# State-space block and path-choosing FFN on eight cores: the last steps in another order, with ten zero products placed anew

**Trace summary.** The page is one execution under the profiler, slowest core; times in us unless marked ns, Lnnn a source line. Parts: engine busy times, 40 slices in busy tenths (PEclk is TensorE's granted clock), DMA queues, the critical chain, the costliest instruction groups (busy, mean ns, idle before and its releaser), DMA issues.

```text
span 176.2 us, 2627 instructions; the slowest of 8 cores (173.4 to 176.2 us)
## 1 busy us (share of the span) xinstructions
PE 133.8 (76%) x784; PEld 79.6 (45%) x784; DVE 132.6 (75%) x237; ACT 130.5 (74%) x296; POOL 124.0 (70%) x101
## 2 busy tenths in 40 slices
PE   6799974959943399759497757997498898787670
PEld 2145862546531165428164521672173575546440
DVE  5176289593677998878999693999999969986323
ACT  2515798995998768998697999358896649968922
POOL 0308623689199999999999999999998938621000
PEclk9999999656999559975879955599956799999965
DMA  5700737589949797019896000367100001001010
GB/s 50 235 4 5 178 66 135 203 185 207 212 103 217 190 182 163 7 28 165 188 222 151 0 5 9 95 112 115 49 0 0 4 0 30 0 6 31 14 32 15
DMA packets 10000, 15.91 MB, mean 90 GB/s; under 512 B 2561, under 2 KB 7297, under 8 KB 9986
## 3 DMA queue, kind: packets, MB, share of 16 engines
q1 hardware_dynamic: 9986, 15.75, 40.5%
HBM read 13.15 MB, written 2.59 MB: 89 GB/s over the span
## 4 chain that ended last, share of the span: by engine, by line
POOL 43%; issue 22%; ACT 10%; PE 9%; DVE 7%; DMA 6%; SPq 1%; POOLq 0%; DVEq 0%
POOL yc L1090 27%; POOL st L1069 12%; DMA head<-in_head 3%; DMA bc_rep<-bc_rows 2%; PE bank L502 2%; DVE st L1232 2%; ACT dec L896 2%; POOL duv L1101 1%; POOL w1m L1144 1%; DVE st L1204 1%; PE dec L725 1%; PE by_bank L564 1%; DVE hn L1172 1%; POOL x1b L1150 1%; DMA bc_rows<-xd 1%
## 5 line engine op out<-in xcount | busy, mean ns | idle before, releaser
L1090 POOL TENSOR_TENSOR yc<-st,bc_rep 128x992 f32<-128x992 f32 (+2 forms) x39 | 70.0, 1804 | 13.3 <-DVE st L1232 13.3
L1232 DVE TENSOR_TENSOR_SCAN st<-dec,st 128x996 f32<-128x996 f32 (+2 forms) x40 | 73.7, 1858 | 5.4 <-ACT dec L896 5.3
L896 ACT ACTIVATE dec<-dt_rep,head 128x248 f32<-128x248 f32 (+2 forms) x156 | 59.4, 423 | 9.4 <-DVE st L1232 9.1
L1069 POOL TENSOR_TENSOR st<-du_rep,bc_rep 128x992 f32<-128x992 f32 (+2 forms) x18 | 35.6, 1979 | 0.0
L596 PE MATMUL by_bank<-yc,mid 128*32 128x248 f32 (+2 forms) x320 | 25.9, 405 | 11.2 <-POOL yc L1090 11.2
L1215 DVE TENSOR_TENSOR st<-du_rep,by_bank 128x992 f32<-128x992 f32 (+2 forms) x18 | 18.2, 1009 | 5.8 <-PE by_bank L580 5.8
L502 PE MATMUL bank<-ht,wcx 128*128 128x248 f32 (+1 forms) x64 | 17.7, 434 | 2.0 <-ACT zs L844 2.0
L596 PEld LDWEIGHTS by_bank<-yc,mid 128*32 128x32 f32 x320 | 7.3, 116 | 23.4 <-POOL yc L1090 16.3
L502 PEld LDWEIGHTS bank<-ht,wcx 128*128 128x128 f32 x64 | 13.3, 234 | 6.6 <-ACT zs L844 2.6
L905 ACT ACTIVATE rs<-mv,eps 128x2 f32<-128x2 f32 (+2 forms) x14 | 4.1, 295 | 10.8 <-DVE mv L1165 6.4
L614 PE MATMUL bank<-tail,zs 128*128 128x128 f32 (+1 forms) x36 | 8.8, 398 | 0.0
(11 more groups left out here) (172 smaller groups left out, 238.3 us busy)
## 6 DMA issues: line engine op xcount, KB each, us to landing
dt_rep<-dt_rows SPq DMA_DIRECT2D x24, 124.0 KB, 4.1
du_rep<-du_rows SPq DMA_DIRECT2D x24, 124.0 KB, 4.7
bc_rep<-bc_rows SPq DMA_DIRECT2D x12, 186.0 KB, 4.6
tail<-in_tail SPq DMA_DIRECT2D x1, 800.0 KB, 5.5
dt_rows<-dtv SPq DMA_DIRECT2D x6, 124.0 KB, 2.7
du_rows<-duv SPq DMA_DIRECT2D x6, 124.0 KB, 2.5
bc_rep<-bc_rows SPq DMA_DIRECT2D x4, 156.0 KB, 3.7
dt_rep<-dt_rows SPq DMA_DIRECT2D x8, 62.0 KB, 3.0
```

Of the source, the lines that this page charges most:

```text
L896: last = activate(cols[:, j, 1:], times[:, j, :], ACT.Exp, scale=a_cols[:, J * k + j, n:n + 1])
L1069: tt(segments(s)[:, :, 1:], replicas(du_rep, c)[:, :, k, :], bc_of(c)[:, 0, n, :].unsqueeze(1).broadcast_to([P, J, CH[c]]), ALU.mult).then ...
L1090: tt(products_of(s), segments(s)[:, :, 1:], bc_of(c)[:, 1, n, :].unsqueeze(1).broadcast_to([P, J, CH[c]]), ALU.mult).then_inc(cmul_done, 1)
L1232: nc.vector.tensor_tensor_scan(states, dec[s % 2][:, 0:size], states, 0.0, ALU.mult, ALU.add).then_inc(scan_done, 1)
```

**Old kernel.**

| what | value |
|---|---|
| median of three runs | 178.61 us (176.79 to 179.43) |
| the profiled execution, its own time | 177.94 us |
| its span on the slowest core (core 7) | 176.2 us; the eight cores 173.4 to 176.2 |
| busy: TensorE, VectorE, ScalarE, GpSimd | 133.8, 132.6, 130.5, 124.0 us |
| last scan, VectorE | 154.87 to 156.07 us |
| last product with C, VectorE | 156.10 to 156.78 us |
| last normalisation, VectorE | 173.73 to 174.08 us |
| granted TensorE clock, 145 to 165 us | 1.00 |
| granted clock, 165 to 170 and 170 to 176.2 us | 0.91 and 0.50 |
| busy in 165 to 170 us: TensorE, VectorE, ScalarE, GpSimd | 3.02, 1.62, 3.15, 0.00 us of 5.00 |

**Computes.**

```python
def mamba(x):                         # x: 1024 tokens x 128, one sequence per core
    h = layernorm(x, w, b)
    x_, z = split(h @ in_proj.T)      # 256 channels each
    u = silu(causal_conv(x_, 4 taps) + conv_b)
    dt, B, C = split(u @ x_proj.T)    # 64, 16, 16
    dt = softplus(dt @ dt_proj.T + bias)
    for t in tokens:                  # h: 256 x 16 states
        h = exp(dt[t] * A) * h + (dt[t] * u[t]) * B[t]
        y[t] = (h * C[t]).sum(states)
    return (y + u * D) * silu(z) @ out_proj.T + x

def ffn(x):                           # 9 paths of 128 -> 32 -> 128, one is chosen for each token
    m = k0 * x[t-1] + k1 * x[t] + k2 * x[t+1]
    hidden = m @ W1[p] + b1[p]
    y = hidden @ W2[p] + b2[p]
    idx = argmax(tanh(m @ Wo1 + bo1) @ Wo2 + bo2)
    return layernorm(x + y[idx]) * gamma + beta

x = layernorm(x + mamba(x))           # norm 0 is inside mamba, this is norm 1
out = layernorm(x + ffn(x))           # norm 2 is inside ffn, this is norm 3
```

**Modification.** It reorders the steps behind the last scan, by new numbers in the tables and a few new functions:

- TensorE: the first half of the last output projection is issued before the last sums. The third group's masks come after the last sum. Its second layer is cut into three pieces (tile 0; the small last part; tile 1), and the last group's hidden layer into two halves, of which the first stands behind tile 1 and the second behind the choice's product. The last group's small hidden layer and its scores stand between those pieces.
- VectorE: the last product with C, the gate and the statistics of norm 1 come before the third group's masking. It takes over the copy of the last transposed x1 and norm 3 of the second group. The third group's norms 2 and 3 come after the last group's choice; its norm 2 comes before the last group's masking, and its norm 3 statistics behind it.
- ScalarE: the table load for tanh stands right behind the last root of norm 1. The last group's hidden values go to the space of `dt_rep` and not to `hid`, so that they needn't wait until the third group's second layer has read `hid`.
- Ten zero products before (4 + 4 + 2) and ten after (3 + 4 + 3), at other places.

```diff
 FFNS = [c for c in range(NC) if FFN_TILES[c]]
+ACT_NORM3 = (FFNS[0], FFNS[-2])
...
 PAST = dict(X1B=7, GATE0=-5, GATE1=2, OUT0=2, OUT=2, STAT1=5, ROOT1=5, NORM1=6, X1T=4, MIX=6, HB=11, HA=13,
             HA_ACT=14, SCORES=13, CHOOSE=14, CHOICE=15, CHOICE8=16, KEEP=17, DVE_KEEP=18, SECOND0=20, SECOND=20,
-            STAT2=24, ROOT2=25, NORM2=26, ROOT3=37, NORM3=39, OUT3=38, X1T_ACT=6, MIX_ACT=9)
+            STAT2=24, ROOT2=25, NORM2=26, STAT3=26, ROOT3=37, NORM3=39, OUT3=38, X1T_ACT=6, MIX_ACT=9)
+
+MIDDLE = dict(PAST, ROOT3=32, NORM3=39, OUT3=40)
 NEAR = dict(X1B=10, GATE0=-6, GATE1=2, OUT0=2, OUT=3, STAT1=5, ROOT1=5, NORM1=7, X1T=4, MIX=10, HB=11, HA=12,
-            HA_ACT=13, SCORES=13, CHOOSE=13, CHOICE=14, CHOICE8=14, KEEP=17, DVE_KEEP=17, SECOND0=19, SECOND=19,
-            STAT2=23, ROOT2=25, NORM2=26, ROOT3=32, NORM3=27, OUT3=33, X1T_ACT=8, MIX_ACT=10)
-LAST = dict(X1B=9, GATE0=-7, GATE1=1, OUT0=2, OUT=2, STAT1=3, ROOT1=1, NORM1=6, X1T=14, TABLE=14, HB=15, HA=19,
-            HA_ACT=29, SCORES=17, CHOOSE=17, CHOICE=22, CHOICE8=29, KEEP=23, DVE_KEEP=19, SECOND0=15, SECOND=39,
-            STAT2=20, ROOT2=30, NORM2=26, ROOT3=36, NORM3=27, OUT3=26, X1T_ACT=6)
+            HA_ACT=13, SCORES=13, CHOOSE=13, CHOICE=14, CHOICE8=14, KEEP=18, DVE_KEEP=19, KEEP_MB=21, SECOND0=19,
+            SECOND=21, SECOND_MB=23, SECOND_LAST=25, STAT2=25, ROOT2=27, NORM2=26, STAT3=28, ROOT3=29, NORM3=30, OUT3=31,
+            X1T_ACT=8, MIX_ACT=10)
+LAST = dict(X1B=9, GATE0=-7, GATE1=1, OUT0=-3, OUT=2, STAT1=2, ROOT1=1, NORM1=4, X1T=4, TABLE=3, X1T_DVE=6, HB=6,
+            SCORES=8, CHOOSE=8, HA=9, CHOICE=10, HA1=10, KEEP=11, HA_ACT=12, CHOICE8=12, DVE_KEEP=11, SECOND0=12,
+            SECOND=13, STAT2=15, ROOT2=16, NORM2=17, STAT3=17, ROOT3=18, NORM3=19, OUT3=20)
 FIRST_B = 4
 LATE = 4
 STEPS = UNITS + 1 + max(*LAST.values(), max(NEAR.values()) - 2 * W) // 2
-LASTBANK = dict(out=6, HB=5, HA0=5, scores=2, choice=2, MA0=4, MB=2, Y=3)
+LASTBANK = dict(out=6, HB=5, HA0=6, scores=2, choice=2, MA0=4, MB=2, Y=3)
...
+        def hid_of(c):
+
+            return hid if c < NC - 1 else dt_rep[:, (NC - 2) % 2, 0:2 * P].rearrange("p (k t) -> p k t", k=BLK)
+
+        def hid8_of(c):
+            return hid8 if c < NC - 1 else dt_rep[:, (NC - 2) % 2, 2 * P:3 * P]
...
+                elif b == 6:
+                    pe.wait_ge(dve_prod, dve_made(UNITS - 1))
...
+            def hidden_half(c, k):
+
+                if k == 0:
+                    take("HA0", c)
+                last = hidden_block(blocks_of("HA0", c, (0, 1))[:, k, :], c, slice(k * P, (k + 1) * P))
+                if k == BLK - 1:
+                    last.then_inc(full_sem("HA0", c), 1)
...
                     mm(bank[:, i * PATHS:(i + 1) * PATHS], ones[PW:PW + 1, :], bo2[PW:PW + 1, :], start=i == 0, stop=False)
-                if c == NC - 1:
-                    keep_busy(4, bank_of("MA0", c))
...
+            def second_tile(c, i):
+
+                bank = bank_of("Y", c)
+                pe.wait_ge(*freed("MA0", c))
+                for k in range(BLK):
+                    last = mm(bank[:, i * DM:(i + 1) * DM], hid[:, k, i * P:(i + 1) * P], w2[:, k, :],
+                              start=False, stop=i == 1 and k == BLK - 1)
+                if i == 1:
+                    last.then_inc(full_sem("Y", c), 1)
+
+            def second_small(c):
+
+                bank = bank_of("Y", c)
+                pe.wait_ge(*freed("MB", c))
+                pe.wait_ge(*freed("choice", c))
+                for i in range(2):
+                    mm(bank[:, i * DM:(i + 1) * DM], hid8[0:PW + PATHS, i * P:(i + 1) * P], w2[0:PW + PATHS, 2, :],
+                       start=False, stop=False)
...
+                if q == 2 * UNITS:
+                    keep_busy(3, bank_of("MA0", FFNS[-2])[:, :])
...
                             masks(c)
                         if q == past(c, "SECOND0"):
                             second_first(c)
+                            if c == FFNS[-2]:
+                                keep_busy(4, bank_of("MA0", NC - 1))
+                            if c == FFNS[-1]:
+                                keep_busy(3, bank_of("x1t", NC - 1)[:, :])
                         if q == past(c, "SECOND"):
-                            second(c)
+                            if c == FFNS[-2]:
+                                second_tile(c, 0)
+                            else:
+                                second(c)
+                        if c == FFNS[-2] and q == past(c, "SECOND_MB"):
+                            second_small(c)
+                        if c == FFNS[-2] and q == past(c, "SECOND_LAST"):
+                            second_tile(c, 1)
                         if q == past(c, "CHOICE"):
-                            if c == FFNS[-2]:
-                                pe.wait_ge(dve_prod, dve_made(UNITS - 1))
-                                keep_busy(4, b_bank)
                             choice(c)
-                            if c == FFNS[-1]:
-                                keep_busy(2, bank_of("MA0", c))
                         if q == past(c, "SCORES"):
                             scores(c)
                         if q == past(c, "HB"):
                             hidden_last(c)
                         if q == past(c, "HA"):
-                            hidden(c)
+                            if c == FFNS[-1]:
+                                hidden_half(c, 0)
+                            else:
+                                hidden(c)
+                        if c == FFNS[-1] and q == past(c, "HA1"):
+                            hidden_half(c, 1)
                         if c < NC - 1 and q == past(c, "MIX"):
                             mix_tokens(c)
...
             def copy_last_hidden(c):
                 act.wait_ge(*full("HB", c))
-                if c > FFNS[0]:
-                    act.wait_ge(*full("Y", c - 1))
                 cols = slice(0, width(c))
                 bank = bank_of("HB", c)
                 activate(tanh_t[PW:2 * PW, cols], bank[PW:2 * PW, cols], ACT.Tanh, bias=b1[PW:2 * PW, 2:3]
                          ).then_inc(tanh_done, 1)
-                activate(hid8[0:PW, cols], bank[0:PW, cols], ACT.Identity, bias=b1[0:PW, 2:3]
+                if FFNS[0] < c < NC - 1:
+                    act.wait_ge(*full("Y", c - 1))
+                activate(hid8_of(c)[0:PW, cols], bank[0:PW, cols], ACT.Identity, bias=b1[0:PW, 2:3]
                          ).then_inc(free_sem("HB", c), 1)
...
-                        if q == past(c, "OUT3") and c < NC - 1:
+                        if q == past(c, "OUT3") and c in ACT_NORM3:
                             norm3(c)
...
-                    if q == past(c, "X1T_ACT"):
+                    if c < NC - 1 and q == past(c, "X1T_ACT"):
                         copy_x1t(c)
...
+            def copy_last_x1t():
+                c = NC - 1
+                dve.wait_ge(*full("x1t", c))
+                a, b = OUT_TILES[c]
+                nc.vector.tensor_copy(x1t[:, 1 + P * a:1 + P * b], bank_of("x1t", c)[:, 0:P * (b - a)]
+                                      ).then_inc(free_sem("x1t", c), 1)
...
                 for c in range(NC):
                     if c in FFNS:
                         if q == past(c, "NORM3"):
-                            if c == NC - 1:
+                            if c in ACT_NORM3:
+                                negative_means(c)
+                            else:
                                 norm3(c)
-                            else:
-                                negative_means(c)
                         if q == past(c, "NORM2"):
                             norm2(c)
+                        if q == past(c, "STAT3"):
+                            norm3_statistics(c)
                         if q == past(c, "STAT2"):
                             norm2_statistics(c)
                         if q == past(c, "DVE_KEEP"):
                             keep_chosen(c)
+                            if c != FFNS[-2]:
+                                keep_small(c)
+                        if c == FFNS[-2] and q == past(c, "KEEP_MB"):
+                            keep_small(c)
                         if q == past(c, "CHOOSE"):
                             choose(c)
+                    if c == NC - 1 and q == past(c, "X1T_DVE"):
+                        copy_last_x1t()
                     if q == past(c, "NORM1"):
```

More of the change, by code:

```diff
@@ L90, in past @@
 def past(c, name):
-    return 2 * W * (c + 1) + (PAST, NEAR, LAST)[max(0, c - NC + 3)][name]
+    return 2 * W * (c + 1) + (PAST, MIDDLE, NEAR, LAST)[max(0, c - NC + 4)][name]
 def parts(c, name):
@@ L713, in second @@
                         for k in ks:
-                            mm(cols[i], hid[:, k, i * P:(i + 1) * P], w2[:, k, :], start=False, stop=False)
+                            mm(cols[i], hid_of(c)[:, k, i * P:(i + 1) * P], w2[:, k, :], start=False, stop=False)
                 pe.wait_ge(*freed("MB", c))
@@ L717, in second @@
```

(23 more changed lines are left out.)

**Estimate beforehand.** After the last scan no engine is full; one chain of small steps across VectorE, ScalarE and TensorE, plus fixed engine orders, sets the end. Rebuilt from the gate on, it gave 2.2 us off 178.61: 176.4 us, range 174.4 to 178.1.

**Effect.** New time over old: 1.010, so slower.

The changed kernel takes 179.91 us (median of four runs, 179.22 to 181.08) against 178.24 for the kernel before (one more run of it than above): 1.010 times, 95% interval 1.0055 to 1.0145. It is slower, not faster.

The account below looks back on a forecast made before the run.

Parts of the forecast that it names:

- Gate and sum ahead of the third group's masking: Front of the chain after the last scan: gate starts near 157.3 instead of 157.65; about 0.2 us survives.
- The copy of the transposed x1, moved to VectorE: After norm 1: free of ScalarE's three normalisations, x1t is there near 160.75 and not 161.82; 1.1 us gained.
- Tanh and the table load: After x1t: with the table loaded earlier, tanh starts near 161.9 in place of 163.55; 1.6 us gained in all.
- the choice: Last group's choice on VectorE: ends near 164.3 instead of 167.24, 3 us early, though not all of this lasts.
- the third group's norm 2 ahead of the last masking: On VectorE: statistics and two passes (0.62 us each) precede the last masking, put at 166.3 to 166.7 against 168.66.
- the 2.2 forecast: Whole chain after the last scan: the summed gain, 2.2 us off 178.61, with 1.4 to 3.5 plausible.
- the strongest way to slower: TensorE at half clock from the transpose on: some 4 us of queued products double, giving 180.3 us; no chance of its own.
- the 3%: Chance given to the changed kernel being slower by over 2%.

**Why the prediction was wrong.**

The forecast was 176.4 us with a range of 174.4 to 178.1; measured were 179.91 us, 1.0% above the kernel before. (The gain of 1.4 to 3.5 us that the forecast called plausible gives 175.1 to 177.2; its range was wider.) The main cause is the place of the last transpose in TensorE's queue, together with a clock that falls to half on some cores. The transpose stands behind the third group's x1 products, which need a bank that the third group's small masking frees, and behind four zero products. With the transpose put ahead of the x1 products, and the zero products where they wait for nothing, the kernel took 176.82 us, 0.7% less than before (ratio 0.993, 0.9883 to 0.9978). Half clock stretches the delay of the transpose behind x1 from 1.8 to 3.1 us, and in the profiled execution the slowest core, which is the metric, is one at half clock. On cores at full clock the change did shorten the *tail*, the time from the start of the last product with C to the start of the last normalisation: from 17.3 to 17.6 us down to 16.3 to 16.4. On the three cores at half clock it is 19.5 to 19.6.

Point by point, in us behind the start of the last product with C, on a core that kept full clock (before: core 7, which lost it 13 us into the tail):

| step | before | forecast | measured |
|---|---|---|---|
| gate starts | 1.55 | 1.2 | 1.2 |
| norm 1 starts | 3.5 | 3.3 | 3.25 |
| x1t is there (its copy ends) | 5.7 | 4.65 | 6.05 |
| tanh starts | 7.45 | 5.8 | 7.0 |
| choice is made | 11.1 | 8.2 | 9.2 |
| last masking starts | 12.6 | 10.2 to 10.6 | 11.3 |
| Y is read | 15.0 | 12.4 to 12.9 | 13.7 |
| last normalisation starts | 17.6 | 15.4 | 16.4 |

1. **Gate and sum ahead of the third group's masking: right at full clock.** Gate and norm 1 came where they were forecast. On the three cores at half clock norm 1 came 1.0 us later than that.
2. **The copy of the transposed x1, moved to VectorE, "is free once the transpose is done", so x1t is there near 4.65: this step failed.** The copy itself was set free from ScalarE's three normalisations, as forecast, but the transpose was late, which the forecast put at nothing: it started 1.8 us after x1 was there at full clock, and 3.1 us at half (0.34 in the kernel before). The forecast has no term for the x1 products and the four zero products that stand ahead of the transpose in TensorE's queue, nor for their wait. The x1 products take over a bank, and the last job of that bank ends with the small masking, which this same change put behind norm 1 on VectorE. The error made here is 1.4 us, and some 1.0 us of it stays to the end of the table: what stands behind it took about the time that the forecast gave it. Without the four zero products the transpose still started 0.9 us (full clock) and 1.4 us (half clock) after x1; ahead of both, 0.15.
3. **Tanh and the table load, the choice, the third group's norm 2 ahead of the last masking: right in their lengths**, each 0.7 to 1.3 us late for the reason of point 2. At full clock the tail did shrink, by 1.2 us for the 2.2 forecast.
4. **The clock: left out of the range, and it was a common case.** The forecast named TensorE at half clock from the transpose on as the strongest way to slower and gave 180.3 us for it, near the 179.91 measured. That is above the top of its range (178.1), and it had no chance of its own: the 3% stood for slower by over 2%, which 180.3 is not. The figure is close in part by luck, since the clock fell on another stretch: ahead of the tail, with full clock back 9 to 10 us into it. The clock fell on five of eight cores in the profiled execution, on three of them ahead of the tail, and those three have tails of 19.5 to 19.6 for 16.3. In the trace that the forecast went by, six of eight cores came to the tail at full clock, with four zero products ahead of the third group's choice; the change makes them three and moves them 1.1 us later, measured from the last product with C. With only that done to the kernel before, the clock fell on all eight cores and their tails grew from 17.5 to 19.2. The time grew by no clear amount (ratio 1.0035, 0.9992 to 1.0079), though the mean span of the slowest core went from 175.8 to 177.2 us.
5. **Which of the two is the cause.** With the moved zero products and the output projection put back as before, and the rest of the queue left as changed, the clock held into the tail on five of eight cores, then fell within or behind TensorE's wait of 1.9 us, and the time stayed at 1.0097 times (1.0041 to 1.0153). With the transpose put ahead of the x1 products and the early fall left, the time was 0.993 times. With both done it was 0.9932 times (0.9889 to 0.9975). So putting the transpose first turns the loss into a gain whether the early fall is there or not, and undoing the early fall alone doesn't. How many cores lose the clock was counted in one execution of each kernel. The clock sets how much the queue costs: at half clock the zero products, x1 products and transpose take 1.6 to 1.9 times as long (1.91 for 1.03, 1.22 for 0.71, 0.42 for 0.27 us), and the tail of the changed order grows by 3.2 us, that with the transpose first by 1.6. Not tried: the zero products moved with the transpose left in its place, the small masking put back ahead of norm 1, and how the number of zero products, their place and the earlier output projection each change the odds of a fall.

The Trainium skill ("TensorE: Matmul & The Clock Gate", section "What's actually happening") says that the clock is gated by how busy TensorE has been recently, with the low rate as the default state. The trace agrees on one core of the changed kernel with its zero products and output projection put back as before, where the queue waits: TensorE busy for 0.45 of 2.00 us, then 0.71 and 0.50 of the clock. It doesn't follow every time: on three cores of the changed kernel the same wait of 1.9 us passed at full clock. Where the clock falls ahead of the tail, on the slowest core of the changed kernel, TensorE's busy share had been 1.00, 0.91 and 0.86 in three stretches of 1 us, so the profile's share doesn't foretell that fall.

Another sentence of that page of the Trainium skill (section "Step-by-step: what each phase is for") has TensorE's products stay in program order, with only weight loads pulled ahead. By it the transpose could not overtake the x1 products, and the trace agrees: on the slowest core the transpose starts at 163.94, where the modelled end of the zero products is 164.15, though x1 was there at 160.85.

**What to carry to other kernels.**

When steps are put in another order on engines with fixed queues, follow each step that moves to the wait that its first instruction carries, the release of a bank above all, and ask what stands behind it in the same queue: a step that is off the chain still delays the chain if it waits ahead of it. Zero products that keep the clock up belong where they wait for nothing and fill a wait that exists anyway; here the same four held the transpose up by 0.9 to 1.7 us behind a wait, and not at all ahead of norm 1. With eight cores and the slowest as the metric, look at all cores: a change that makes the tail 1 us shorter on three cores and 2 us longer on three is a slower kernel.

**What the runs showed of the hardware.**

- The granted clock can fall while the profile shows TensorE at 0.86 to 1.00 busy (155 to 156 us, core 5 of the changed kernel). Whether it falls there depended on zero products: with four ahead of the choice in the kernel before six of eight cores kept full clock, with three some 1 us later none did (one profiled execution each).
- Zero products can bring the clock back. With four of them left out of the changed kernel, six cores lost the clock ahead of the tail, and four of them stayed at half clock to its end or nearly, with TensorE busy 11.3 of the 12 us from 162 to 174 on one of them, and tails of 22.5 to 22.7 us; two had it back after 9 to 10 us. With the zero products, half clock ended 9 to 10 us into the tail on all three cores that had lost it ahead.
- The four zero products (bf16, 128x128 by 128x512) took 1.03 us at full clock and 1.91 at half, the transpose of one tile 0.27 and 0.42.
